# Rows turned back four steps later, and projections placed one step ahead and taken first by VectorE and ScalarE

### Which function is being tuned?

```python
# layer 1, xn = _layernorm(x)
q = (x @ wq.T + bq).reshape(Bx, Sx, H, DK).transpose(0, 2, 1, 3)
k = (x @ wk.T + bk).reshape(Bx, Sx, H, DK).transpose(0, 2, 1, 3)
v = (x @ wv.T + bv).reshape(Bx, Sx, H, DV).transpose(0, 2, 1, 3)
q, k = _rope(q, k)                       # x * cos + rotate(x) * sin
scores = jnp.einsum('bhqd,bhkd->bhqk', q, k)
scores = jnp.where(causal[None, None], -jnp.inf, scores)
attn = jax.nn.softmax(scores / math.sqrt(DK), axis=-1)
out = jnp.einsum('bhqk,bhkd->bhqd', attn, v)
...
return out @ wo.T + bo
# the mixture of the same layer
out = X
for e in range(E):
    h = jax.nn.silu(jnp.einsum('btsd,dh->btsh', xs, W1[e])) * jnp.einsum('btsd,dh->btsh', xs, W3[e])
    y = jnp.einsum('btsh,hd->btsd', h, W2[e])
    mask = (topi == e)[..., None]
    out = out + jnp.where(mask, y, 0.0).sum(axis=2)
```

### What does the change do?

The rows are returned at step 12 of the attention, not 8. TensorE issues the projection that belongs to step s + 1 within step s, after the second turn and ahead of the first product with the values; the first of them stands ahead of step 0. ScalarE takes the copies out of a lent bank (bias of a projection, turned output, turned rows) right behind its first copy of the step, ahead of an exponential and the second copy. VectorE rotates a projection at the head of its step, ahead of the two maxima and the division.

```diff
@@ -446,7 +446,7 @@
         RING = [G[1], G[0], FM, G[4]]
         V_BANK = [G[2], G[3], FM, G[0]]
         PROJECT_AT, OUT_STEP = (2, 3), 1
-        PLACE_AT, NUMBER_AT, RETURN_STEP = 2, 9, 8
+        PLACE_AT, NUMBER_AT, RETURN_STEP = 2, 9, 12
         GATHER_AT, ADD_AT, WEIGH_AT, SCATTER_AT = (1, 4, 5, 6, 9, 12, 13, 14), 17, 15, (20, 21, 22, 25, 28, 29, 30, 33)
         STORE_AFTER, ROWS_AFTER = 9, 11
         TURN_STEPS = (24, 26, 27, 28)
@@ -1057,12 +1057,12 @@
                 pe.wait_ge(yf_d.sem, yf_d.at(b))
                 scores(b, 0)
                 scores(b, 1)
+                project(b, 2)
                 for s in range(STEPS):
                     j, t_ = s // TILES, s % TILES
                     key = loan[s][0] if s in loan else (None, None)
-                    if key[0] == "proj":
-                        project(b, key[1])
-                    elif key[0] == "out":
+                    following = loan[s + 1][0] if s + 1 in loan else (None, None)
+                    if key[0] == "out":
                         turn_out(b, key[1])
                     elif key[0] == "turn":
                         turn_rows(b, key[1], take(b, key))
@@ -1081,6 +1081,8 @@
                     turn(b, 2 * s + 1)
                     if t_ == 0 and s + 2 < STEPS:
                         scores(b, s + 2)
+                    if following[0] == "proj":
+                        project(b, following[1])
                     weigh_values(b, 2 * s)
                     if t_ and s + 2 < STEPS:
                         scores(b, s + 2)
@@ -1308,9 +1310,6 @@
                     copy_turned(b, 2 * s)
                     if f is not None and s % 2 == 0:
                         front_step(f, s // 2, (1,))
-                    if s + 1 < STEPS:
-                        exponentials(b, 2 * s + 2)
-                    copy_turned(b, 2 * s + 1)
                     key = loan[s][0] if s in loan else (None, None)
                     if key[0] == "proj":
                         add_bias(b, key[1])
@@ -1318,6 +1317,9 @@
                         copy_out(b, key[1])
                     elif key[0] == "turn":
                         rows_turned(b, key[1])
+                    if s + 1 < STEPS:
+                        exponentials(b, 2 * s + 2)
+                    copy_turned(b, 2 * s + 1)
                     if s + 1 < STEPS:
                         exponentials(b, 2 * s + 3)
                     if f is not None and s % 2 and s // 2 + 1 < STATES:
@@ -1785,14 +1787,14 @@
                 for s in range(STEPS):
                     j, t_ = s // TILES, s % TILES
                     key = loan[s][0] if s in loan else (None, None)
+                    if key[0] == "proj":
+                        rotate(b, key[1])
                     if s + 1 < STEPS:
                         largest(b, 2 * s + 2)
                         largest(b, 2 * s + 3)
                     if t_ == 0 and j:
                         divide(b, j - 1)
-                    if key[0] == "proj":
-                        rotate(b, key[1])
-                    elif key[0] == "return" and t is not None:
+                    if key[0] == "return" and t is not None:
                         give_back(t, ring_bank[key])
                     if s == 1:
                         gate_weights(b)
```

### Where does the old version spend its time?

How to read it: one execution, slowest core, us unless ns; L and a number is a source line. 1 busy time by engine, 2 the same in 40 slices (tenths; PEclk the granted TensorE clock), 3 DMA queues, 4 the chain that set the end, 5 groups by cost and what they waited for, 6 DMA issues and landing times.

```text
span 2909.2 us, 38779 instructions
## 1 busy us (share of the span) xinstructions
PE 2210.0 (76%) x11640; PEld 1519.0 (52%) x11640; DVE 1641.0 (56%) x2929; ACT 1182.3 (41%) x2702; POOL 956.3 (33%) x581
## 2 busy tenths in 40 slices
PE   3257878877798777976788777887779877788785
PEld 1033556554565545654456545655556555565564
DVE  2953775456754666546765467545675466644231
ACT  2222653434533454334543345333453345423441
POOL 0320661036510563006620176103641057302401
PEclk8577889987899888887899878998799888989897
DMA  2000012211122111211113111221112211131123
GB/s 89 0 15 5 35 67 65 83 52 34 57 89 83 40 47 48 97 65 33 47 60 109 52 38 66 66 83 52 36 55 90 82 40 47 51 122 55 58 73 123
DMA packets 82452, 175.06 MB, mean 60 GB/s; under 512 B 11448, under 2 KB 42560, under 8 KB 81984
## 3 DMA queue, kind: packets, MB, share of 16 engines
q1 hardware_dynamic: 78144, 164.05, 16.8%
q0 software_dynamic: 4096, 8.40, 1.0%
HBM read 123.71 MB, written 15.14 MB: 48 GB/s over the span
## 4 chain that ended last, share of the span: by engine, by line
PE 47%; issue 21%; DVE 11%; POOL 10%; ACT 9%; DMA 2%; SPq 0%; ACTq 0%; POOLq 0%; DVEq 0%
PE G L895 7%; PE G L999 4%; PE G L1014 4%; PE FM L988 4%; POOL REG L1879 3%; POOL YG L1893 3%; PE G L906 2%; PE G L988 2%; DVE HS L1468 2%; PE G L976 2%; PE G L1031 2%; PE FM L718 2%; POOL Y L1868 2%; ACT REG L1258 2%; PE FM L865 1%
## 5 line engine op out<-in xcount | busy, mean ns | idle before, releaser
L1868 POOL TENSOR_TENSOR Y<-Y,HC 128x1024 f32<-128x1024 f32 x128 | 322.9, 2523 | 340.4 <-DVE HC L1480 340.1
L1279 ACT ACTIVATE REG<-G 128x128 f32<-128x128 f32 (+3 forms) x512 | 222.9, 435 | 517.4 <-PE G L999 514.9
L1879 POOL TENSOR_TENSOR REG<-REG,cos_t 128x512 f32<-128x512 f32 x128 | 223.0, 1743 | 570.0 <-ACT REG L1258 569.0
L1014 PE MATMUL G<-REG 128*128 128x64 f32 x2560 | 378.3, 283 | 0.5 <-DVE REG L1761 0.4
L1014 PEld LDWEIGHTS G<-REG 128*128 128x128 f32 x2560 | 364.9, 211 | 1.1 <-issue 0.9
L1468 DVE TENSOR_TENSOR_SCAN HS<-DA,D 128x1024 f32<-128x1024 f32 x128 | 336.1, 2626 | 12.8
L895 PEld LDWEIGHTS G<-XGT,MW 128*128 128x128 f32 x1920 | 296.5, 239 | 57.6 <-issue 57.5
L895 PE MATMUL G<-XGT,MW 128*128 128x128 f32 x1920 | 304.4, 326 | 18.9 <-DMA MW<-moe 18.9
L988 PE MATMUL G<-REG 64*128 64x128 f32 (+3 forms) x768 | 246.5, 536 | 88.8 <-ACT REG L1258 57.7
L988 PE MATMUL FM<-REG 64*128 64x256 f32 (+1 forms) x256 | 143.9, 648 | 175.3 <-ACT EW L1289 65.1
L999 PE MATMUL G<-ident,REG 128*128 128x128 f32 x1280 | 255.3, 302 | 21.1 <-ACT REG L1279 19.1
(11 more groups left out here) (279 smaller groups left out, 3760.0 us busy)
## 6 DMA issues: line engine op xcount, KB each, us to landing
MW<-moe SPq DMA_DIRECT2D x120, 768.0 KB, 4.3
REG<-ROT SPq DMA_DIRECT2D x256, 128.0 KB
EW<-experts SPq DMA_DIRECT2D x16, 514.5 KB, 4.3
XG<-x_rows SPq DMA_DIRECT2D x8, 960.0 KB, 5.6
y_rows<-YO SPq DMA_DIRECT2D x120, 64.0 KB, 1.5
X<-xT SPq DMA_DIRECT2D x8, 256.0 KB, 5.7
W<-weights SPq DMA_DIRECT2D x1, 2048.0 KB, 9.5
REG<-xT SPq DMA_DIRECT2D x8, 256.0 KB, 3.0
```

Source lines behind the costliest of these rows:

```text
L1014: mm = pe.matmul(G[3][:, col:col + DK], PT[:, n % 2, c * P:(c + 1) * P], V[:, c, j * P + h * DK:j * P + (h + 1) * DK], start=c == 0, stop= ...
L1279: act.activation(PT[:, n % 2, 0:width], G[2][:, 0:width], ACT.Copy).then_inc(pt_copy.sem, 1)
L1868: pool.tensor_tensor(Y[:, :, :], Y[:, :, :], HC[:, n % 2, :, :], ALU.add).then_inc(y_add.sem, 1)
L1879: pool.tensor_tensor(rotated, rotated, cos_t[:, :], ALU.mult).then_inc(rope_d.sem, 1)
```

### What were the times without the change?

| | |
|---|---|
| median of 3 runs | 2894.98 us (2887.19 to 2903.43) |
| the profiled execution | 2911.0 us, span 2909.2 us |
| busy PE, PEld, DVE, ACT, POOL | 2210.0 (76%), 1519.0 (52%), 1641.0 (56%), 1182.3 (41%), 956.3 (33%) us |
| granted TensorE clock, mean | 0.856 |
| chain that ended last | PE 47%, issue 21%, DVE 11%, POOL 10%, ACT 9%, DMA 2% |

### What did the forecast say?

TensorE was taken to lead the attention half, waiting on other engines. Return 42, copies 45 and projections 16 us sum to 103, less about 13 for VectorE's scan: 2895 - 90 = 2805 us, range 2750 to 2865.

### Faster or slower?

Run time went down by 3.8%.

The changed kernel takes 2776.86 us (2768.96 to 2794.62), the kernel before 2891.09 us: a ratio of 0.962, with a 95% interval of 0.9543 to 0.9697. It is faster by about 114 us.

What follows compares the result with a forecast made beforehand.

Steps and rivals of the forecast that it cites:

- The return wins 6 us in each of seven batches: TensorE's waits for GpSimd's row sum, averaging 8.0 us, go; 3 to 4 us return at step 9; 42 us won.
- The copies ahead in ScalarE's queue win 45 us: Attention scores without a following projection start at once; of about 42 and 18 us of waits, 45 us counted.
- Where a projection follows, little is won: Output steps: projection waits for the same late exponential; 1 us a batch, 1 us for first pair's earlier projections: 16 us.
- VectorE's scan takes back 13 us: Attention half: about 13 us of the 103 us gain is lost because VectorE's scan limits instead.
- The strongest way to the other side: 14 projections a batch each delay weighting 1.5 us, 168 us over 8 batches; about 2960 us; slower by over 0.5%: 0.08.

### Why the prediction of 2805 us held, and why two of its terms did not

The main cause. The kernel became faster mainly because ScalarE takes the turned output (and the turned rows for the experts) out of the PSUM bank that the next scores need, before an exponential that is late. That move alone, with everything else as before, took 2773.65 us against 2893.84, 120 us less. Returning the expert rows four steps later is a second gain: alone it took 2850.33 us against 2890.84, 40 us less. Issuing the projections a step ahead took 73 us of this back, and the whole change took 2776.86 us. In the kernel before, the copy stood in ScalarE's queue behind an exponential that waited for VectorE's maxima, and these stood behind the scan. The scores needed the bank, and TensorE waited 127.9 us for that in 56 output steps. In the kernel with this move alone the same scores waited 4.4 us in all, as the trace's groups by form show; with the return at step 12 beside it, 4.3 us:

```profile
L988 PE MATMUL FM<-REG 64*128 64x512 f32 x128 | 73.8, 657 | 4.4 <-ACT REG L1258 4.4
```

```profile
L988 PE MATMUL FM<-REG 64*128 64x512 f32 x128 | 73.0, 650 | 4.3 <-ACT REG L1258 4.3
```

The line for the kernel before was:

```profile
L988 PE MATMUL FM<-REG 64*128 64x512 f32 x128 | 96.1, 840 | 133.3 <-ACT EW L1289 65.1 <-ACT MW L1289 62.8 <-ACT REG L1258 5.3
```

Of the 127.9 us only about 41 came back elsewhere with the move alone: 20 us before projections (20.6 against 0.3) and 21 us before scores that wait for a bias copy (118.8 against 98.1). The mean of one of these matmuls fell from 840 to 657 ns, since the scores no longer start behind an idle stretch of up to 5 us, after which the granted clock is low (0.55 behind the wait of 3.02 us at step 13, from 1053.99 to 1057.70). The mechanism is one of queue order: the instructions are the same. The Trainium skill says under "PSUM — Partial Sum Buffer", section "Engine vs sequencer instructions", that the queues of ScalarE, VectorE and GpSimd are strictly first in, first out. The trace of the kernel before agrees: a copy of 0.69 us, whose input had been there since the output turn ended at 1069.84 us, started right behind the late exponential and the second copy, at 1073.70 us.

The moves add up so. Copies of output and rows first: 2894 to 2774. Return of the rows four steps later, added to that: to 2723. Bias copies and VectorE's rotation ahead: to 2704. Projections a step ahead: back to 2777. Other orders of adding them would share the 114 us out differently; a kernel with all of the change but these copies was not run.

Point by point:

- *The return wins 6 us in each of seven batches, 42 us, after 3 to 4 us that come back where VectorE numbers the places.* Right. The return alone won 40.5 us, and in the changed kernel VectorE waited 3.3 us in each batch at step 9. The gain depends on its surroundings, however: 51 us beside the copies (2773.65 to 2722.54), 79 us beside everything else (2856.13 to 2776.86). With the return alone the scores' wait for the turned output grew from 127.9 to 146.9 us: at step 9, an output step, it was 0.66 us in one batch while the return stood at step 8, and 3.51 us with the return moved to step 12. With the copies first this wait stays at 4.3 us, but another grows with the return, that of scores for a bias copy (L988 on a G bank), from 60.6 to 82.6 us. Why the return is worth 79 us beside the whole change was not isolated.
- *The copies ahead in ScalarE's queue win 45 us, as only two of three late waits and the turned rows are counted.* The mechanism was right, the size too small by a factor of 2.7: the move alone won 120 us. I had left out the output steps with a projection behind them, since the projection would wait there anyway. At the head of its own step it waits far less: 20.6 us in all in the kernel with the copies ahead alone, against 186.2 us in the changed kernel.
- *Where a projection follows, little is won; the projection a step ahead wins about 16 us with that of the first pair.* This step failed, in its sign. The observation it rests on was right: the projection waits for the same late exponential. But I took the wait as moved from one place to another. The changed kernel had the projections ahead of the products and scores, and with only them put back at the head of their own steps it took 2704.20 us, 73 us less. A wait ahead of a step's last products and scores holds them up; behind them, the wait is covered in part. In one output step with the same 4.2 us scan, the way to the next step's first turn took 10.33 us with the projection ahead and 6.60 us with it behind.
- *VectorE's scan takes back 13 us.* It did take something: the 128 scans took 383.3 us in all, 336.1 before, 2995 against 2626 ns each. What that cost in time was not measured.
- *The strongest way to the other side: each projection holds up the weighting by 1.5 us for its bank, 168 us in all.* The hold-up is real: 186.2 us of waits before projections. It came out at 73 us net, not 168, since the early projection also takes waits away: with it the scores wait 18.9 us in all for bias copies, with the projections at the head of their own steps 113.3 us. There the projections still wait 29.4 us, so the two waits together are 205.1 against 142.7 us: 62 of the 73 us.

So the forecast of 90 us less (114 were measured) held by luck, because two errors cancelled: the copies were worth 120 us, not 45, and the projections cost 73 us where I had counted a gain of 16. The 18 us of the bias copies and the rotation were not in the sum at all. The time was right; the picture of the output steps was not.

### What carries over to other kernels?

Where an engine with a fixed order frees a buffer for another engine, put the copy that frees it ahead of any work in that queue whose input may be late; here a copy of about 0.7 us, moved past one exponential and one other copy in 56 output steps, was worth 120 us together with the copies of the turned rows. On the receiving side do the reverse: issue work that has to wait for the late result behind all work that is ready, and do not count a wait as merely moved until you have looked at what stands behind it. And take a change of several moves apart: the whole was worth 114 us, and without one of its moves 187 us.

### What did the runs show of the hardware?

The same scan of 128x1024 took 2.29 us in some steps and 4.24 in others. Two pairs of rows, VectorE's scan and GpSimd's addition beside it, show when. In the kernel before, from the timeline of all engines, the scan starts first, by 0.04 us:

```profile
1070.10 2.29 DVE L1468 TENSOR_TENSOR_SCAN HS<-DA,D 128x1024 f32<-128x1024 f32 x1
...
1070.14 4.39 POOL L1868 TENSOR_TENSOR Y<-Y,HC 128x1024 f32<-128x1024 f32 x1
```

In the changed kernel the addition starts 0.27 us ahead of the scan at 1012.84 us that took 4.24 us; from GpSimd's timeline:

```profile
1012.57 2.36 POOL L1870 TENSOR_TENSOR Y<-Y,HC 128x1024 f32<-128x1024 f32 x1
1015.08 2.82 POOL L1920 DMA_INDIRECT x_rows<-XW,place_i  x1
...
1021.72 0.98 POOL L1920 DMA_INDIRECT x_rows<-XTOK,place_i  x1 [0.16 <-issue]
```

In these rows the one that starts first takes its 2.3 us, and the other takes about 2 us more, as if it had stood still until the first was done (1014.93, and with 2.29 us for the scan 1017.22; it ended at 1017.08). The indirect DMA's issue that began during the scan took 2.82 us, one with no scan beside it 0.98 us. The whole traces bear this out for most scans. In all 128 scans of the kernel before, and in 121 of the 128 of the changed kernel, the scan took 2.29 us plus what was left of a GpSimd computation that had started ahead of it, within 0.2 us. In the kernel before 58 scans had one ahead of them, in the changed kernel 98, and the mean scan went from 2626 to 2995 ns. The other seven took 3.7 to 4.0 us; an indirect DMA's issue was running when they began, and the GpSimd computation behind it was not held up. So a shift of 0.3 us between the two queues can make the scan, and all that waits for the maxima behind it, 2 us later. The Trainium skill, "SBUF — State Buffer", section "Who interferes with whom", says that a VectorE instruction with two inputs in SBUF contends with a GpSimd instruction that reads SBUF, and that the order of issue decides who is held up. These rows agree with it. No run took the overlap away, so what it costs the kernel stays open.

In one output step, followed in two kernels, TensorE's granted clock fell behind an idle stretch. The windows view of this step, 13 (bounds and length in us, then busy us and instructions of PE, PEld, DVE, ACT and POOL, granted clock, DMA share, GB/s), first the changed kernel (ahead of the 3.66 us wait, the wait, and two stretches behind it):

```profile
1012.83:1014.63 1.80, 1.62 (x13) 1.08 (x12) 1.79 (x1) 0.94 (x2) 1.80 (x1) 1.00 0.29 108
1014.63:1018.29 3.66, 0.00 (x2) 0.01 (x1) 3.66 (x4) 0.76 (x4) 3.12 (x2) 0.71 0.00 0
1018.29:1020.20 1.91, 1.91 (x3) 0.88 (x4) 0.83 (x1) 1.39 (x4) 0.99 (x1) 0.50 0.10 34
1020.20:1023.20 3.00, 3.00 (x12) 1.39 (x11) 0.75 (x1) 0.00 (x0) 2.34 (x2) 0.54 0.18 66
```

and the kernel with the projections in their old place (the 1.98 us wait, and the stretch behind it):

```profile
1001.48:1003.46 1.98, 0.00 (x2) 0.00 (x1) 1.98 (x4) 0.73 (x3) 1.59 (x1) 1.00 0.00 0
1003.46:1006.00 2.54, 2.54 (x10) 1.82 (x10) 1.97 (x3) 1.89 (x6) 1.62 (x1) 0.65 0.08 26
```

The granted clock was 1.00, the level of 2.4 GHz, before the 3.66 us wait and 0.50, the level of 1.2 GHz, right behind it. One matmul of the scores took 1.22 us behind that wait; in the other kernel the scores ran ahead of the wait, at 1.00, and the same shape took 0.69 us. So a wait on the path can cost more than its own length.
